# Small operands of a pass over all nodes placed in PSUM, in a four-layer graph network

### What is the reference?

```python
h = maximum(layernorm(x), 0)
x = x + L0(h)   # spline conv: softmax-weighted segment sum over edges, + h @ root_weight + bias
h = maximum(layernorm(x), 0)
x = x + L1(h)   # maximum(segment_max(mlp(h[src], h[dst], edge_attr), dst), h)
h = maximum(layernorm(x), 0)
x = x + L2(h)   # relu(segment_sum(a * msg, dst) + curr), zero where no edge ends
h = maximum(layernorm(x), 0)
# L3, GCN with self loops, then an edge statistic
hw  = h @ W
out = relu(segment_sum(hw[col] * (dinv[col] * dinv[row]), row) + b)
e   = abs(out[src] - out[dst]) ** 2
x   = x + tanh(segment_sum(e, src) / maximum(count(src), 1))
```

### What does the change do?

The two stages get a PSUM tile of 128 x 412 elements. The products' shares, both totals, the second reciprocal root, the first layer's bias row, the last layer's bias row, the stage's keys and its degree roots lie there; bias rows and keys are copied in once in each stage. The operations that read them keep their sizes: the passes over 128 x 768 elements were and are cut into pieces of 384. One reciprocal root, used beside a product that is already in PSUM, stays in SBUF.

```diff
-def equal_keys(nc, M, name, g, rows, same, cross):
-    mine = M.key[name][:, cols(g)]
+def equal_keys(nc, key, g, rows, same, cross):
+    mine = key[:, cols(g)]
...
-        self.gaps, self.fade, self.dens, self.share = (sb(k, [P, KB, SLOTS]) for k in ("n_gaps", "n_fade", "n_dens", "n_share"))
+        self.gaps, self.fade, self.dens, self.share = (sb(k, [P, KB, SLOTS]) for k in ("n_gaps", "n_fade", "n_dens", "n_share0"))
+        small = ps("n_small", [P, KB * SLOTS + 2 * KB + 2 * F + T + 2 * G])
+        self.share = small[:, 0:KB * SLOTS].rearrange("p (k q) -> p k q", q=SLOTS)
+        self.total = small[:, KB * SLOTS:KB * SLOTS + KB]
+        self.rstd = small[:, KB * SLOTS + KB:KB * SLOTS + 2 * KB]
+        lo = KB * SLOTS + 2 * KB
+        self.bias0, self.b3row = small[:, lo:lo + F], small[:, lo + F:lo + 2 * F]
+        self.key, self.dinv = small[:, lo + 2 * F:lo + 2 * F + T], small[:, lo + 2 * F + T:]
...
-        self.total, self.ssq, self.root, self.rstd = (sb(k, [P, KB]) for k in ("n_total", "n_ssq", "n_root", "n_rstd"))
+        self.ssq, self.root, self.rstd0 = (sb(k, [P, KB]) for k in ("n_ssq", "n_root", "n_rstd0"))
...
+            if c == 0:
+                s.done(nc.vector.tensor_copy(self.bias0, M.bias0[:, :]))
...
-                acc[1][:, b, :], X[:, b, :], along(M.bias0[:, :], KB // 2), ALU.add)))
+                acc[1][:, b, :], X[:, b, :], along(self.bias0, KB // 2), ALU.add)))
...
-            s.done(nc.vector.reciprocal(self.rstd[:, :], self.root[:, :]))
+            s.done(nc.vector.reciprocal(self.rstd0[:, :], self.root[:, :]))
...
-                equal_keys(nc, M, "dst", g, keys[:, u, :, :], same[g % 2], cross[g % 2]).then_inc(keys_free, 1)
+                equal_keys(nc, nodes.key, g, keys[:, u, :, :], same[g % 2], cross[g % 2]).then_inc(keys_free, 1)
...
+            s.done(nc.vector.tensor_copy(nodes.key, M.key["dst"][:, :]))
...
-        dinv = sb("dinv", [P, 2 * G])
...
-                s.done(nc.vector.tensor_copy(dinv[:, 0:G], M.dinv[:, cols(g)]))
+                s.done(nc.vector.tensor_copy(nodes.dinv[:, 0:G], M.dinv[:, cols(g)]))
...
-                equal_keys(nc, M, "src", g, keys[:, u, :, :], same[g % 2], cross[g % 2]).then_inc(keys_free, 1)
+                equal_keys(nc, nodes.key, g, keys[:, u, :, :], same[g % 2], cross[g % 2]).then_inc(keys_free, 1)
...
-                s.done(nc.vector.tensor_tensor(scaled[:, :, :], both[:, :, :], rep(dinv[:, :], F), ALU.mult))
-                s.sync()
-                nc.vector.tensor_tensor(biased[:, :, :], scaled[:, :, :], along(M.b3row[:, :], 2 * G), ALU.add).then_inc(biased_ready, 1)
+                s.done(nc.vector.tensor_tensor(scaled[:, :, :], both[:, :, :], rep(nodes.dinv, F), ALU.mult))
+                s.sync()
+                nc.vector.tensor_tensor(biased[:, :, :], scaled[:, :, :], along(nodes.b3row, 2 * G), ALU.add).then_inc(biased_ready, 1)
...
+            s.done(nc.vector.tensor_copy(nodes.key, M.key["src"][:, :]))
+            s.done(nc.vector.tensor_copy(nodes.b3row, M.b3row[:, :]))
```

More of the change, by code:

```diff
@@ L1473, in body @@
                 wait(dve, sums_ready, g)
-                equal_keys(nc, M, "dst", g, keys[:, u, :, :], same, cross).then_inc(keys_free, 1)
+                equal_keys(nc, M.key["dst"], g, keys[:, u, :, :], same, cross).then_inc(keys_free, 1)
                 weigh(g, u, 3)
@@ L1643, in vector @@
                                                self.psR[k][:, :, :].rearrange("p n (a f) -> p (n a) f", f=F),
-                                               rep(self.rstd[:, m * k:m * k + m], F), ALU.mult))
+                                               rep(self.rstd0[:, m * k:m * k + m], F), ALU.mult))
             dve.wait_ge(self.xs_used, c + 1)
@@ L1997, in edges @@
                 s.done(nc.vector.tensor_tensor(both[:, 0:G, :], CS[u][:, :, 0:F], M.H[:, 0, cols(g), :], ALU.add))
-                s.done(nc.vector.tensor_copy(dinv[:, 0:G], M.dinv[:, cols(g)]))
+                s.done(nc.vector.tensor_copy(nodes.dinv[:, 0:G], M.dinv[:, cols(g)]))
                 dve.wait_ge(keys_in[u], 16 * (i + 1))
                 wait(dve, sums_ready, g - 1)
-                equal_keys(nc, M, "src", g, keys[:, u, :, :], same[g % 2], cross[g % 2]).then_inc(keys_free, 1)
+                equal_keys(nc, nodes.key, g, keys[:, u, :, :], same[g % 2], cross[g % 2]).then_inc(keys_free, 1)
                 norm.sum_squares(dve, g)
                 dve.wait_ge(droot_ready, g + 1)
-                s.done(nc.vector.reciprocal(dinv[:, G:2 * G], droot[:, :]))
+                s.done(nc.vector.reciprocal(nodes.dinv[:, G:2 * G], droot[:, :]))
                 dve.wait_ge(norm.rooted, g + 1)
@@ L2007, in edges @@
                 s.sync()
-                s.done(nc.vector.tensor_tensor(factor[:, :], norm.rstd[:, :], dinv[:, G:2 * G], ALU.mult))
+                s.done(nc.vector.tensor_tensor(factor[:, :], norm.rstd[:, :], nodes.dinv[:, G:2 * G], ALU.mult))
                 s.sync()
```

### What does the profiler show before the change?

The page is one execution under the profiler, slowest core; times in us unless marked ns, Lnnn a source line. Parts: engine busy times, 40 slices in busy tenths (PEclk is TensorE's granted clock), DMA queues, the critical chain, the costliest instruction groups (busy, mean ns, idle before and its releaser), DMA issues. The chain is left out here.

```text
span 4953.3 us, 32593 instructions
## 1 busy us (share of the span) xinstructions
PE 1931.5 (39%) x6434; PEld 1307.9 (26%) x6434; DVE 3212.6 (65%) x9010; ACT 1211.0 (24%) x2584; POOL 3604.4 (73%) x3172
## 2 busy tenths in 40 slices
PE   1366666671222222215655656333333232223220
PEld 0133333341111111113333333233233122222210
DVE  3477777884555555546666666677777477766765
ACT  0122223331222222212222222222222122222222
POOL 7577777446777777767777787567777678888865
PEclk7677777875555555556666666555555555555555
DMA  7622222222333333323333333455555354445448
GB/s 300 242 79 79 79 79 79 85 74 84 101 99 93 100 101 101 101 56 76 64 61 62 64 64 62 94 137 137 116 135 116 84 118 101 116 104 122 100 90 327
DMA packets 395781, 530.17 MB, mean 107 GB/s; under 512 B 248521, under 2 KB 281210, under 8 KB 380858
## 3 DMA queue, kind: packets, MB, share of 16 engines
q1 hardware_dynamic: 108458, 283.02, 16.7%
q0 software_dynamic: 166208, 97.04, 15.2%
q10 hardware_dynamic: 120912, 148.02, 9.4%
HBM read 337.20 MB, written 190.62 MB: 107 GB/s over the span
## 5 line engine op out<-in xcount | busy, mean ns | idle before, releaser
L1243 POOL DMA_INDIRECT sums<-e_part,sum_at x392 | 646.8, 1650 | 217.6 <-issue 106.3
L1218 PE MATMUL e_psV<-e_V,e_same 128*128 128x33 f32 x1176 | 288.1, 358 | 500.6 <-ACT e_part L1958 353.3
L1377 PE MATMUL e_psB<-e_WB,e_hT 128*128 128x512 f32 x392 | 325.5, 926 | 305.1 <-DVE e_prod L1441 305.1
L1218 PEld LDWEIGHTS e_psV<-e_V,e_same 128*128 128x128 f32 x1176 | 261.8, 286 | 562.1 <-issue 529.4
L1243 POOL DMA_INDIRECT square_sums<-e_part,square_at x196 | 325.2, 1659 | 83.5 <-issue 57.0
L286 PE MATMUL e_psT<-ident,e_h 128*128 128x128 f32 x294 | 107.2, 432 | 685.4 <-ACT e_h L1794 280.0
L585 PE MATMUL e_psX<-e_WB,e_hT 128*128 128x425 f32 x392 | 268.5, 779 | 258.0 <-DVE e_prod L724 234.8
L286 PE MATMUL e_psT<-ident,H 128*128 128x128 f32 x98 | 33.7, 448 | 752.0 <-ACT H L279 752.0
L498 POOL DMA_INDIRECT softmax<-e_new,softmax_at x196 | 193.7, 988 | 181.3 <-DVE e_new L716 131.3
L257 ACT ACTIVATE e_sq<-e_diff 128x256 f32<-128x256 f32 x147 | 61.2, 416 | 925.7 <-DVE e_diff L252 925.7
L888 POOL DMA_INDIRECT maxes<-e_new,max_at x196 | 224.6, 1146 | 76.0 <-issue 59.9
(11 more groups left out here) (306 smaller groups left out, 7492.5 us busy)
## 6 DMA issues: line engine op xcount, KB each, us to landing
H<-softmax ACTq DMA_DIRECT2D x33, 1632.0 KB, 7.2
softmax<-H SPq DMA_DIRECT2D x1, 53312.0 KB, 145.0
e_nA<-maxes ACTq DMA_DIRECT2D x33, 1584.0 KB, 7.9
maxes<-zeros SPq DMA_DIRECT2D x49, 1056.0 KB, 6.1
sums<-zeros SPq DMA_DIRECT2D x49, 528.0 KB, 5.1
e_keys<-keyT_src SPq DMA_DIRECT2D x98, 256.0 KB, 3.7
e_keys<-keyT_dst SPq DMA_DIRECT2D x98, 256.0 KB, 3.3
d_S<-square_sums SPq DMA_DIRECT2D x17, 792.0 KB, 8.8
```

The lines of the kernel that those rows point to most:

```text
L1218: last = nc.tensor.matmul(psV[:, j, :], same[:, j, :], V[:, j, 0:width], start=True, stop=not first)
L1243: nc.gpsimd.indirect_dma_start(out=sums, out_offset=rows_at(at, G * g + j), in_=part[g % 2][:, j, :], in_offset=None, compute_op=ALU.add). ...
L1377: nc.tensor.matmul(psB[j % 2][:, :, :].rearrange("p f b -> p (f b)"), hT[:, 0, :], WB2[:, j, :, :].rearrange("p f b -> p (f b)"), start=Tr ...
```

### How long did it take before?

| | before |
|---|---|
| time, median of 3 | 4956.4 us (4956.37 to 4957.24) |
| the profiled execution | 4955.04 us, span 4953.3 us |
| GpSimd (POOL) busy | 3604.4 us, 73% |
| VectorE (DVE) busy | 3212.6 us, 65% |
| TensorE (PE) busy | 1931.5 us, 39% |
| ScalarE (ACT) busy | 1211.0 us, 24% |

### Faster or slower?

Change in run time: -0.48%.

| | before | after |
|---|---|---|
| median of 5 runs | 4957.24 us (4956.37 to 4961.70) | 4936.40 us (4928.95 to 4937.54) |
| ratio to before, 95% interval | | 0.9952 (0.9938 to 0.9967) |
| span of the profiled execution | 4953.3 us | 4934.7 us |
| GpSimd busy | 3604.4 us | 3579.6 us |
| VectorE busy | 3212.6 us | 3209.7 us |

The kernel is 0.48% faster. GpSimd, whose instructions are the same and whose code the diff leaves alone, is busy 25 us less; VectorE, whose operations changed, only 3 us less.

The account below looks back on a forecast made before the run. GpSimd was taken to set the pace of two stages, held up by VectorE's SBUF operands for about 60 us; a third of it, about 20 us, nearly all on the path, would go, giving 4938 us (4918 to 4954).

Parts of the forecast that it names:

- What bounds the stages: Two stages running the node pass beside edge groups: GpSimd's gathers and adds set the pace; VectorE has slack.
- 54 us of real waits: Last edge stage: only about 54 us of GpSimd's gaps are real waits, beyond issue gaps of about 0.3 us each.
- The cause: Two stages: VectorE passes with all operands in SBUF hold up GpSimd; a gather takes 1.19 us against 0.94 to 1.02.
- The size: Gathers and adds of the two stages: about 60 us of excess, a third over changed operations, so about 20 us.
- One term of its sum: Gathers, 196 of each: excess of 0.06, 0.05 or 0.08 us over an undisturbed mean of about 0.97 us.
- Nearly all on the path: Two stages: of the about 20 us of GpSimd excess removed, nearly all shortens the kernel.
- The way to the other side: Small repeated operands hardly hold GpSimd, PSUM reads delay VectorE's replies: near 4960 us; chances 0.28 within 0.2%, 0.05 slower.
- the gather of 1.19 us: Gather running into a two-operand VectorE pass all in SBUF: took 1.19 us, against 0.94 to 1.02 beside idle or small work.

### Why was the prediction right?

The prediction was 4938 us (4918 to 4954), and 4936.4 was measured, against 4957.2 before. The way to the time was the one that was forecast; that the number came so close is in part luck, since two misses in it nearly cancel. "Lengthening" is here what an indirect DMA instruction on GpSimd takes beyond its time without disturbance.

- **What bounds the stages.** It said that GpSimd, which issues the indirect gathers and adds, sets the pace of the two stages. It does: before the change its instructions (726 us) and their 587 gaps of about 0.30 us fill some 900 of the last stage's 928.6 us, and with the change GpSimd lost 14.6 us of busy time there and the stage 16.7 us. The prediction's 54 us of real waits in that stage were too many: 17.7 of them are 58 gaps of at most 0.3 us, as short as the issue gap between any two of these instructions.
- **The cause.** It said that VectorE's operations with all operands in SBUF lengthen GpSimd's instructions. This is the main cause of the measured gain. Of the gathers and adds that met, among the operations with two SBUF operands, only those that the change moves, 39 of 146 and 22 of 65 took over 0.1 us too long before and none of 121 and 71 after. With the same tile in SBUF, and all else as changed, the ratio to the kernel before was 1.0000 (0.9991 to 1.0009). With the second SBUF operand taken from the large passes over nodes as well (their sums and maxima left out), the kernel took 4904.7 us against 4951.8 for the kernel before, timed beside it, and the lengthening was 4.2 us in place of 62.3. The Trainium skill, page "SBUF — State Buffer", section "Who interferes with whom", states that a VectorE instruction with two SBUF inputs contends with a GpSimd instruction that reads SBUF, and one with at most one SBUF input outside the two-port modes does not; the trace agrees, with 0.137 us of mean lengthening for a gather beside passes with two large SBUF operands and 0.002 us beside operations with one operand in PSUM.
- **The size.** It took about 60 us of lengthening in all, from mean times, and a third of it for the operations that change, from one piece of the node pass that it followed: 20 us. Counted over every instruction, it was 62.3 us, and 23.1 us went, 37%. One term of its sum was too large: the gathers of the first of the two stages come in twos, of 1.02 and 0.98 us, so their undisturbed mean is 1.00 us and not 0.97, and its sum is nearer 57.
- **"Nearly all on the path".** True for the last stage: 14.8 us of lengthening gone, 16.7 us shorter. Not for the stage before: 8.3 us gone, 3.4 us shorter. There each group has only four gathers, where the last stage has eight, and what GpSimd saves it partly waits for the earlier adds to land: 80.4 us of such waits before, 85.6 after, 98.9 with all the large passes relieved. The two misses, a larger share and a smaller yield, nearly cancel.
- **The way to the other side.** It said that operations with a small repeated operand might hold GpSimd hardly at all, and that PSUM reads might delay VectorE, for 4960 us. Neither came: a gather beside them lost 0.057 us on average, less than the 0.137 beside the passes with two large operands but not nothing, and a share product takes 547 ns with its small operand in PSUM against 552. A sign against it lay in the trace of the kernel before: the gather of 1.19 us that the prediction showed, the first behind an add and so 0.17 us too long, met the end of a centring, which is a pass with a small repeated operand, and beside it only operations of 128 x 128 elements or less.

What stays open: the operands of the node pass alone in PSUM gave 19 us and those of the edge groups alone 11, together more than the 21 of both. Whether an instruction of GpSimd is held depends on which VectorE pass it meets, and each version shifts that: the lengthening left beside the untouched large passes differs from version to version. How much of the difference this is, beside the width of the intervals (about 4 to 7 us either way), was not separated. Not all of the 11 us need come from GpSimd's instructions: in the profile of that run the first of the two stages was 3.8 us shorter than before (740.0 against 743.8) while GpSimd was busy 1.6 us longer in it.

### What carries over to other kernels?

Where GpSimd issues indirect DMAs back to back and sets the pace, look at the spread of its durations, not only at their mean: the shortest ones tell what an instruction costs undisturbed, and the VectorE operations beside the long ones tell who holds it. Moving one operand of those operations from SBUF to PSUM, even a small repeated one, cost VectorE nothing measurable here (547 ns against 552) and freed GpSimd; the gain is only as large as the share of the lengthening that these operations cause, and a wait on the landing of earlier DMAs can take part of it back.

### What did the runs show of the hardware?

The hold is short and depends on how the instructions meet: no gather or add was held by more than 0.46 us in the kernel before, and none by more than 0.53 us with the new tile in SBUF, although VectorE ran operations with two SBUF operands back to back for up to 9 us and one pass takes about 0.55 us. So an instruction of GpSimd is not shut out for the whole run of passes; it loses less than one pass and then goes on. The Trainium skill's page "SBUF — State Buffer" says in its section "Who interferes with whom", as an inference, that a two-operand VectorE operation should not stall the writing of DMA descriptors, since that needs the write side alone; here the instructions that issue indirect DMAs, which also read their row numbers from SBUF, do get longer, and which part of their work is held was not measured. The hold beside a small repeated operand, 0.057 us a gather against 0.137 beside two large ones, was seen in this kernel alone, and why it is the smaller was not tested.

VectorE is held in turn. The copy of 4 degree roots for each edge group took 161 to 306 ns in the kernel before, where it went from SBUF to SBUF, 159 to 433 ns with the new tile in SBUF, and 150 to 159 ns when it wrote PSUM. Of the copies of over 175 ns, 13 of 21 before and 13 of 14 with the tile in SBUF ended 1.05 us after the start of an add that took 1.58 us, so they waited for a point within that add and not for its end. The durations, of the kernel before, of the one with the new tile in SBUF and of the changed kernel (count: ns min/median/max):

```profile
L1998 DVE COPY e_dinv<-dinv x49: 161/164/306, 3907.2 to 4779.2; 128x4 f32<-128x4 f32 x49
```

```profile
L2007 DVE COPY e_n_small<-dinv x49: 159/161/433, 3911.7 to 4788.8; 128x4 f32<-128x4 f32 x49
```

```profile
L2007 DVE COPY e_n_small<-dinv x49: 150/158/159, 3904.3 to 4758.5; 128x4 f32<-128x4 f32 x49
```

All 49 copies together took 10.0 us before and 7.7 after; whether that cost time was not tested.
